# State-space stage: where the two exponentials and the exponent products of a couple stand in their queues

## Chip, cores and metric

The kernel runs on one core of one Trainium2 chip. The metric is the device time of one execution in microseconds: 11845.85 us, the median of three runs (11845.09 to 11861.82).

## What is computed

The reference is a chain of six layers over x of shape 8 x 64 x 32 x 32: a twelve-deep selective state-space block, a convolutional attention layer, and four attention and expert layers. The change touches only the first, which for each of the 12 parameter sets runs

```
A = -exp(A_log)
delta, Bm, Cm = split(x @ dbc_w.T, [32, 48])
delta = softplus(delta @ dtp_w.T + dtp_b)
h_t = exp(delta_t * A) * h_(t-1) + delta_t * Bm_t * x_t      # 64 channels x 16 states
y_t = sum over the states of h_t * Cm_t
return y + x * D
```

once forward (on xf) and once backward (on xb) over 1024 tokens, with xf and xb softplus projections of the normalized input, and then adds (x1 + x2) * z + skip, z = silu(xp).

## The kernel before

Two images go together (128 partitions, two times 64 channels), so there are 4 pairs, and 12 layers times 4 pairs make 48 **turns**, one parametrized loop body with the first and the last turn written apart. A turn has 32 **units** k: two directions, two halves of the 1024 tokens, and 8 groups of states in each. A unit has one exponential of 128 x 1024, two scans of 128 x 512 and one product with C. Two units make a **couple** c = k // 2.

Every engine runs its own program in order and waits for semaphores; the place in the program text is the place in the queue. For a couple and its units the steps are:

- `exponents(t, c)` on TensorE (L286 and L289, here X(c)): 16 matmuls that fill both `ring` PSUM tiles, one for each unit of the couple. It waits until both tiles have been read (`e_read`), so for both exponentials of couple c - 1.
- `decay(t, k)` on ScalarE (L428, here D(k)): dA = exp of ring[k % 2]. It waits for X of its couple and, as there are four dA tiles, for scan k - 4.
- `inputs(t, k)` on TensorE (L304, here B(k)): one matmul into one of two B_ps banks; it waits for scan k - 2.
- `scan(t, k)` on VectorE (L691): needs D(k) and B(k), and the product of unit k - 8 (eight h tiles).
- `output_part` on GpSimd (L602), or `output_aside` on VectorE (L699) for k in 3, 6, 15, 17, 20, 24: hC = h * C. It waits for scan k and for y of couple (k - 4) // 2 (four hC tiles).
- `add_y(t, c)` on TensorE (L313, here y(c)): issued in unit 2 * (c + 3), three couples later.
- `scale_y` on VectorE (L710) after each fourth couple.

In between lie the **jobs**, the small matrix products of this and the next turn (normalization, projections, softplus arguments, rows of B and C). Each is a product into the single bank `pp` on TensorE and a reading of it on ScalarE (for comb0 and comb1 on VectorE); a job's product waits until the job before it has been read. Two tables give the unit of each job: `front` (rest1_0 in unit 1, rest1_1 in 3, rest0_0 in 22, rest0_1 in 24) comes at the unit's start, `back` (one job in nearly every unit) at its end. On ScalarE `early` and `between` follow: work on whole tiles at fixed units, such as Exp and Ln of the softplus in units 15, 17, 20 and 26, the table change and Silu in unit 9, and `rates`, the exponential of A_log for the next turn, in unit 29. The first exponent products of the next turn need rates. GpSimd's own work of that kind is also placed by unit.

The order within a unit before: on TensorE front job, B(k + 1), then y in even units and X(c + 2) in odd ones, back job. On ScalarE front job, D(k + 2), back job, early, between. SyncE fetches the C rows for each couple and, once a turn, the parameters (L240).

Of the kernel before, what the change touches and what calls it, by code (L numbers as in the profile page):

```python
# [58 lines left out]
def ssm_stage(nc, x_in, params, consts, selectors, c_rows, x_sb, t_sb):  # L59
# [8 lines left out]
    UNITS = 2 * NST  # L68
    COUPLES = UNITS // 2
# [7 lines left out]
    front = {1: "rest1_0", 3: "rest1_1", 22: "rest0_0", 24: "rest0_1"}  # L77
# [9 lines left out]
    def serial(body, name, last=False):  # L87

        if isinstance(body, int) and body < 0:
            return opening.index(name) + 1  # L90
        i = (own_jobs if last else everything).index(name)
        missing = isinstance(body, int) and body == 0 and i < everything.index("comb0")
        return body * FULL + len(opening) + i + (1 if missing else 0)
# [19 lines left out]
    with ExitStack() as ctx:  # L113
# [46 lines left out]
        def ge(engine, sem_, value):  # L160

            if not isinstance(value, int) or value > 0:
                engine.wait_ge(sem_, value)

        def vec(col):
            return par[:, col:col + 1]

        def strip(i):
            return slice(i * STRIP, i * STRIP + STRIP)
# [7 lines left out]
        def unit(k):  # L177

            d, hh, jq, b = k // NST, k // GROUP % 2, k % GROUP // 2, k % 2
            return d, hh if d == 0 else 1 - hh, jq, b  # L180
# [24 lines left out]
        with nc.Block() as block:  # L205
# [53 lines left out]
            def _(pe):  # L259
# [13 lines left out]
                def exponents(t, c, opened=False):  # L273

                    if c >= COUPLES:
                        t, c = t + 1, c - COUPLES
                    d, half, jq, _ = unit(2 * c)
                    ge(pe, e_read, t * UNITS + 2 * c)
                    if c == 0:
                        pe.wait_ge(pool_ahead, pool_a.after("q0", t))  # L280
                        pe.wait_ge(act_ahead, act_a.after("rates", t))
                    elif c == COUPLES // 2:
                        pe.wait_ge(pool_ahead, pool_a.after("delta1", t))
                        pe.wait_ge(pool_early, pool_e.after("q1", t))
                    for s in range(4):
                        M(ring[s // 2][:, halves[s % 2]], rates[strip(s), jq * P:(jq + 1) * P], delta[d][strip(s), halves[half]],  # L286
                          start=True, stop=False)
                    for s in range(4):
                        made = M(ring[s // 2][:, halves[s % 2]], stack[strip(s), :], q[d][strip(s), halves[half]],  # L289
                                 start=False, stop=True)  # L290
                        if s % 2 == 1:
                            made.then_inc(e_made, 1)

                def inputs(t, k, last):

                    if k >= UNITS:
                        t, k = t + 1, k - UNITS
                    d, half, jq, b = unit(k)
                    if k == 0:
                        pe.wait_ge(job_read, serial(t - 1, "low0_1"))  # L300
                    elif k == NST:
                        pe.wait_ge(job_read, serial(t, "low1_1", last))
                    ge(pe, scanned, t * SCANS + 2 * (k - 2) + 2)
                    M(B_ps[k % 2][:, :], sel[:, 2 * jq + b, :], Bpart[d][:, halves[half]], start=True, stop=True).then_inc(b_made, 1)  # L304
# [19 lines left out]
                def own(t, name, last):  # L324

                    begin(t, name, last)
                    if name[:3] == "BC1":
                        product(par[:, W_BC:W_BC + P], u[1][:, in_half(name)])
                    elif name[:5] == "rest1":
                        take_off(0)  # L330
                    elif name[:4] == "low1":
                        take_off(1)
                    elif name[:2] == "sk":
                        pe.wait_ge(act_ahead, act_a.after("w_d", t))
                        M(pp[:, :], w_d[:, :], u[0][:, in_half(name)], start=True, stop=False)
                        M(pp[:, :], w_d[:, :], u[1][:, in_half(name)], start=False, stop=True).then_inc(job_made, 1)
                    elif name == "comb0":
                        combine(t - 1, 0)
                    elif name == "comb1":
                        combine(t, 1)  # L340
# [32 lines left out]
                def job(t, name, first, last):  # L373

                    if name is None:
                        return
                    if name in opening:
                        if not last:
                            ahead(t + 1, name)
                    elif not (first and name == "comb0"):  # L380
                        own(t, name, last)

                def turn(t, first, last):

                    for k in range(UNITS):
                        c = k // 2
                        job(t, front.get(k), first, last)
                        if not (last and k + 1 >= UNITS):
                            inputs(t, k + 1, last)
                        if k % 2 == 0:  # L390
                            if c >= LATE:
                                add_y(t, c - LATE)
                            elif not first:
                                add_y(t - 1, c - LATE + COUPLES)
                        elif not (last and c + 2 >= COUPLES):
                            exponents(t, c + 2)
                        job(t, back.get(k), first, last)

                pe.wait_ge(loaded, 64)
# [16 lines left out]
            def _(act):  # L416
# [5 lines left out]
                def decay(t, k):  # L422

                    if k >= UNITS:
                        t, k = t + 1, k - UNITS
                    act.wait_ge(e_made, t * UNITS + k + 1)
                    ge(act, scanned, t * SCANS + 2 * (k - DECAYS) + 2)
                    A(dA[k % DECAYS][:, :], ring[k % 2][:, :], ACT.Exp, scale=-1.0).then_inc(e_read, 1)  # L428
# [84 lines left out]
                def between(t, k):  # L513

                    if k == 8:
                        act.wait_ge(job_read, serial(t - 1, "var_1"))
                        A(rstd[:, :], rstd[:, :], ACT.Exp, scale=-0.5).then_inc(act_ahead, 1)
                    elif k == 11:
                        act.wait_ge(pool_ahead, pool_a.after("xhat", t))
                        A(xn[:, :], xn[:, :], ACT.Identity, bias=vec(V_LB), scale=vec(V_G)).then_inc(act_ahead, 1)  # L520
                    elif k == 12:
                        A(w_d[:, :], ident, ACT.Copy, scale=vec(V_D)).then_inc(act_ahead, 1)
                    elif k == 15:
                        logarithm(t, "cf", 0)
                    elif k == 17:
                        logarithm(t, "cb", 1)
                    elif k == 20:
                        logarithm(t, "dt0", 0)
                    elif k == 25:
                        act.wait_ge(pool_ahead, pool_a.after("dx0", t))  # L530
                        if not (isinstance(t, int) and t == 0):
                            act.wait_ge(pool_early, pool_e.after("q1", t - 1))
                        scale_log(0).then_inc(act_ahead, 1)
                    elif k == 26:
                        logarithm(t, "dt1", 1)
                    elif k == 29:
                        A(rates[:, :], par[:, W_ALOG:W_ALOG + QUADS * P], ACT.Exp).then_inc(act_ahead, 1)

                def early(t, k, first, last):
# [12 lines left out]
                def job(t, name, last):  # L552

                    if name is None or name[:4] == "comb":
                        return
                    if name in opening:
                        if not last:
                            ahead(t + 1, name)
                    else:
                        own(t, name, last)  # L560

                def turn(t, first, last):

                    for k in range(UNITS):
                        job(t, front.get(k), last)
                        if not (last and k + 2 >= UNITS):
                            decay(t, k + 2)
                        job(t, back.get(k), last)
                        early(t, k, first, last)
                        if not last:  # L570
                            between(t + 1, k)
# [1791 lines left out]
UNITS, UNIT = (4, 3), 4  # L2363
# [1144 lines left out]
```

## Time and profile before

| | before |
|---|---|
| median of the runs | 11845.85 us |
| the profiled execution | 11793.07 us |
| its span | 11791.3 us |
| mean granted TensorE clock | 0.854 |
| PE busy | 8602.3 us, 73% |
| DVE busy | 6852.8 us, 58% |
| ACT busy | 5255.3 us, 45% |
| POOL busy | 5988.6 us, 51% |

PE is TensorE, PEld its weight loads, DVE VectorE, ACT ScalarE, POOL GpSimd, SP SyncE. The page gives busy times of the whole span and, in 40 slices of it, how busy each engine was in tenths. The state-space stage takes slices 3 to 26. A share of busy time says little where an engine has gaps between short pieces of work; there the waits view tells whom an engine waited for, and the timeline in which order. The releaser that a row names is the one that came last by the profile.

### The profile page before, as it was taken

The numbers are of one execution on the slowest core, as the hardware profiler recorded it, in microseconds if no ns is written. First come the engines' busy times: TensorE is split into PE (matmuls) and PEld (weight loads), VectorE is DVE, ScalarE is ACT, GpSimd is POOL, SyncE is SP. The second block draws the span as 40 slices with busy tenths as digits, with TensorE's granted clock in tenths as the row PEclk, the third lists the DMA queues.
The fourth block names the chain that finished last, engine by engine and source line by source line (L and its number), as shares of the span: only waits on it lengthen the run. The fifth ranks groups of instructions, "written<-read, shape, count | busy, mean of one in ns | idle before, by whom it ended". The sixth has DMA issues, their size and how long they took to land. (4 is left out here: it accounts for less than half of the span.)

```text
span 11791.3 us, 141133 instructions
## 1 busy us (share of the span) xinstructions
PE 8602.3 (73%) x46087; PEld 3568.3 (30%) x46087; DVE 6852.8 (58%) x7530; ACT 5255.3 (45%) x7189; POOL 5988.6 (51%) x3431
## 2 busy tenths in 40 slices
PE   0167777777777777777777777797997899997469
PEld 0022222222222222222222222232333677775432
DVE  8646666666666666666666666633775555552334
ACT  0054554545455544555554445322764355442124
POOL 0045555555555555555555555534001777776027
PEclk9578888888888888888888888887997899996569
DMA  0112222222222222222222222200001222221012
GB/s 8 30 55 63 65 63 63 65 63 63 65 65 63 65 65 63 65 65 65 65 65 63 65 63 65 70 4 9 1 1 7 38 27 27 27 27 13 4 50 89
DMA packets 258964, 561.47 MB, mean 48 GB/s; under 512 B 102018, under 2 KB 125570, under 8 KB 256434
## 3 DMA queue, kind: packets, MB, share of 16 engines
q1 hardware_dynamic: 211538, 540.50, 16.4%
q0 software_dynamic: 47136, 17.04, 3.3%
q8 instruction: 189, 3.10, 0.1%
q14 instruction: 101, 0.83, 0.0%
HBM read 504.92 MB, written 50.92 MB: 47 GB/s over the span
## 5 line engine op out<-in xcount | busy, mean ns | idle before, releaser
L602 POOL TENSOR_TENSOR hC<-h,Cb 128x1024 f32<-128x1024 f32 x1248 | 3008.1, 2427 | 2688.4 <-PE y_ps L313 2678.1
L691 DVE TENSOR_TENSOR_SCAN h<-dA,B_ps 128x512 f32<-128x512 f32 x1536 | 1772.2, 1203 | 1365.9 <-PE B_ps L304 1182.4
L286 PE MATMUL ring<-delta,rates 32*128 32x512 f32 x6144 | 1109.2, 797 | 1635.5 <-ACT dA L428 1591.3
L691 DVE TENSOR_TENSOR_SCAN h<-dA,h,B_ps 128x512 f32<-128x512 f32 x1536 | 1858.2, 1261 | 495.6 <-PE B_ps L304 431.2
L428 ACT ACTIVATE dA<-ring 128x1024 f32<-128x1024 f32 x1536 | 1540.5, 1017 | 539.1 <-PE ring L289 528.3
L2773 POOL DMA_INDIRECT g_got<-scratch_node,g_idx x1152 | 1147.1, 996 | 359.9 <-issue 350.7
L2823 PE MATMUL g_pick<-g_third,g_hot 128*128 128x256 bf16 x10752 | 1263.6, 275 | 0.0
L289 PE MATMUL ring<-q,stk 32*128 32x512 f32 x6144 | 1152.3, 828 | 0.0
L2823 PEld LDWEIGHTS g_pick<-g_third,g_hot 128*128 128x128 bf16 x10752 | 1020.1, 98 | 206.3 <-issue 81.4
L286 PEld LDWEIGHTS ring<-delta,rates 32*128 32x128 f32 x6144 | 270.5, 206 | 2088.3 <-ACT dA L428 1846.3
L313 PE MATMUL y_ps<-hC,stk 128*32 128x512 f32 x6144 | 847.5, 625 | 4.1 <-POOL hC L602 4.1
L2869 ACT ACTIVATE g_hot<-g_fill 128x512 bf16<-128x512 f32 x896 | 485.8, 594 | 653.9 <-PE g_fill L2806 652.2
L2934 DVE COPY_PREDICATED g_pick<-g_bits,g_pick 128x512 f32<-128x512 int32 (+3 forms) x896 | 369.1, 412 | 540.0 <-PE g_pick L2823 516.0
L304 PE MATMUL B_ps<-Bpart,sel 96*128 96x512 bf16 x1536 | 615.8, 401 | 23.5 <-DVE h L691 23.3
L1464 ACT ACTIVATE g_both<-g_ab 128x1024 f32<-128x1024 f32 x512 | 497.1, 1023 | 215.3 <-PE g_ab L1386 214.8
L289 PEld LDWEIGHTS ring<-q,stk 32*128 32x128 f32 x6144 | 415.0, 245 | 484.9 <-issue 484.9
L2618 POOL DMA_INDIRECT scratch_place<-r_adst,start_idx x64 | 62.9, 983 | 917.1 <-DVE r_adst L2653 897.9
L699 DVE TENSOR_TENSOR hC<-h,Cb 128x1024 f32<-128x1024 f32 x288 | 514.4, 1786 | 0.0
L1386 PE MATMUL g_ab<-g_query,g_key 32*128 32x512 f32 x2048 | 498.6, 636 | 9.5 <-ACT g_both L1464 9.5
L1522 DVE TENSOR_REDUCE g_mrow<-g_top 128x1 f32<-128x1024 f32 x256 | 313.4, 1224 | 233.5 <-PE g_top L1414 224.3
L2249 PE MATMUL o_ps<-o_con,o_key 128*128 128x128 f32 x224 | 50.6, 420 | 451.5 <-DVE o_key L2302 370.2
L1414 PE MATMUL g_top<-g_plain,g_key 32*128 32x512 f32 x1024 | 313.6, 690 | 71.3 <-DVE g_mrow L1522 69.4
(514 smaller groups left out, 13042.8 us busy)
## 6 DMA issues: line engine op xcount, KB each, us to landing
Cb<-scratch_c_rows SPq DMA_DIRECT2D x3072, 128.0 KB, 2.7
eb_share<-scratch_gate_rows SPq DMA_DIRECT2D x128, 256.0 KB, 3.5
par<-in_ssm SPq DMA_DIRECT2D x48, 643.5 KB, 3.9
scratch_edge<-g_out SPq DMA_DIRECT2D x64, 384.0 KB, 2.3
g_got<-scratch_node,g_idx POOLq DMA_INDIRECT x1152, 2.6
scratch_c_rows<-rows SPq DMA_DIRECT2D x192, 64.0 KB, 2.4
scratch_place<-s_zero SPq DMA_DIRECT2D x4, 1024.0 KB, 10.7
g_tgt<-scratch_place SPq DMA_DIRECT2D x1, 4096.0 KB, 15.4
```

The lines of the kernel that those rows point to most:

```text
L286: M(ring[s // 2][:, halves[s % 2]], rates[strip(s), jq * P:(jq + 1) * P], delta[d][strip(s), halves[half]], start=True, stop=False)
L289: made = M(ring[s // 2][:, halves[s % 2]], stack[strip(s), :], q[d][strip(s), halves[half]], start=False, stop=True)
L304: M(B_ps[k % 2][:, :], sel[:, 2 * jq + b, :], Bpart[d][:, halves[half]], start=True, stop=True).then_inc(b_made, 1)
L313: added = M(y_ps[strip(s), :], stack[:, 0:STRIP], hC[(2 * c + s // 2) % OUTS][:, halves[s % 2]], start=c % 4 == 0, stop=c % 4 == 3)
L428: A(dA[k % DECAYS][:, :], ring[k % 2][:, :], ACT.Exp, scale=-1.0).then_inc(e_read, 1)
L602: G.tensor_tensor(in_two(hC[k % OUTS]), in_two(hst[k % STATES]), spread(k), ALU.mult).then_inc(prod_ready, 1)
L691: V.tensor_tensor_scan(out[:, ::step], dA[k % DECAYS][:, halves[dh]][:, ::step], B_ps[k % 2][:, ::step], begin, ALU.mult, ALU.add).then_in ...
L699: V.tensor_tensor(in_two(hC[k % OUTS]), in_two(hst[k % STATES]), spread(k), ALU.mult).then_inc(aside_ready, 1)
L1386: last = M(pair_ps[h][:, halves[branch]], key[p % 3][rows, j * P:(j + 1) * P], query[p % 3][rows, halves[half]], start=True, stop=True)
L1464: A(both[g % 2][:, h, :, :].rearrange("p a t -> p (a t)"), pair_ps[h][:, :], ACT.Exp).then_inc(exped, 1)
L2773: nc.gpsimd.indirect_dma_start(out=got[g][:, j, :], out_offset=None, in_=node_tbl, in_offset=Off(ap=idx[b % 2][:, at + j:at + j + 1], axis ...
L2823: last = nc.tensor.matmul(to, ones[:, q, v, k, :], third[part][:, v * RESTS:(v + 1) * RESTS, :].rearrange("p r f -> p (r f)"), start=(v == ...
```

## The change

ScalarE issues the exponentials of units k + 2 and k + 3 together at the start of each even unit k, ahead of that unit's front job, instead of one in each unit between front and back job. TensorE issues X(c + 2) at the start of the odd unit, ahead of B(k + 1) and of the front job; and in all units B(k + 1) goes ahead of the front job. ScalarE computes `rates` in unit 28 instead of 29. No instruction is added or removed.

```diff
@@ tensor engine, turn()
                     for k in range(UNITS):
                         c = k // 2
-                        job(t, front.get(k), first, last)
+                        if k % 2 == 1 and not (last and c + 2 >= COUPLES):
+                            exponents(t, c + 2)
                         if not (last and k + 1 >= UNITS):
                             inputs(t, k + 1, last)
+                        job(t, front.get(k), first, last)
                         if k % 2 == 0:
                             if c >= LATE:
                                 add_y(t, c - LATE)
                             elif not first:
                                 add_y(t - 1, c - LATE + COUPLES)
-                        elif not (last and c + 2 >= COUPLES):
-                            exponents(t, c + 2)
                         job(t, back.get(k), first, last)
@@ scalar engine, between()
                         logarithm(t, "dt1", 1)
-                    elif k == 29:
+                    elif k == 28:
                         A(rates[:, :], par[:, W_ALOG:W_ALOG + QUADS * P], ACT.Exp).then_inc(act_ahead, 1)
@@ scalar engine, turn()
                     for k in range(UNITS):
+                        if k % 2 == 0 and not (last and k + 2 >= UNITS):
+                            decay(t, k + 2)
+                            decay(t, k + 3)
                         job(t, front.get(k), last)
-                        if not (last and k + 2 >= UNITS):
-                            decay(t, k + 2)
                         job(t, back.get(k), last)
                         early(t, k, first, last)
```

## Rows read from the trace of the kernel before

**Rows 1.** Page, parts 1 and 2: busy time, and granted clock in 40 slices.
```profile
PE 8602.3 (73%) x46087; PEld 3568.3 (30%) x46087; DVE 6852.8 (58%) x7530; ACT 5255.3 (45%) x7189; POOL 5988.6 (51%) x3431
...
PEclk9578888888888888888888888887997899996569
```

**Rows 2.** Instructions of L240: durations in ns, first and last start in us.
```profile
L240 SPq DMA_DIRECT2D par<-in_ssm x47: 355/365/380, 662.5 to 7332.4; - x47
```

**Rows 3.** Windows, ten turns: length, busy PE, PEld, DVE, ACT, POOL, clock, DMA.
```profile
2000.00:3450.00 1450.00, 1038.79 (x4819) 308.83 (x4811) 889.75 (x760) 726.69 (x919) 848.50 (x360) 0.87 0.22 64
```

**Rows 4.** Waits, the same ten turns: us in total, times, longest us.
```profile
POOL hC L602 <- PE y_ps L313: 562.2, 120, 7.6
...
PE ring L286 <- ACT dA L428: 337.8, 130, 4.9
DVE h L691 <- PE B_ps L304: 315.5, 123, 8.6
```

**Rows 5.** Timeline of PE, one couple: start, duration, line, out<-in, idle before.
```profile
3620.14 1.14 PE L286 MATMUL ring<-delta,rates 32*128 32x512 f32 x8 [2.05 <-ACT dA L428]
...
3622.61 2.08 PE L267 MATMUL pp<-xp,par 128*128 128x512 f32 x2
3624.47 0.59 PE L304 MATMUL B_ps<-Bpart,sel 96*128 96x512 bf16 x1
3624.99 1.07 PE L313 MATMUL y_ps<-hC,stk 128*32 128x512 f32 x8
...
3631.29 1.73 PE L286 MATMUL ring<-delta,rates 32*128 32x512 f32 x8 [3.90 <-ACT dA L428]
```

**Rows 6.** Timeline of ACT, the same couple and one D pair later.
```profile
3624.72 0.69 ACT L433 ACTIVATE sq<-pp,par 128x512 f32<-128x512 f32 x1 [4.63 <-PE pp L267]
...
3626.02 1.06 ACT L439 ACTIVATE sq<-sq 128x1024 f32<-128x1024 f32 x1
...
3628.16 1.00 ACT L428 ACTIVATE dA<-ring 128x1024 f32<-128x1024 f32 x1
...
3630.20 1.03 ACT L428 ACTIVATE dA<-ring 128x1024 f32<-128x1024 f32 x1
...
3639.47 1.92 ACT L428 ACTIVATE dA<-ring 128x1024 f32<-128x1024 f32 x2
```

**Rows 7.** Timeline of PE, a couple at the full clock (X(14)).
```profile
3671.88 1.14 PE L286 MATMUL ring<-delta,rates 32*128 32x512 f32 x8 [1.38 <-ACT dA L428]
...
3673.81 1.13 PE L267 MATMUL pp<-u,w_dt 128*128 128x512 f32 x2
3674.78 0.38 PE L304 MATMUL B_ps<-Bpart,sel 96*128 96x512 bf16 x1
3675.09 1.07 PE L313 MATMUL y_ps<-hC,stk 128*32 128x512 f32 x8
```

**Rows 8.** Groups by line, ten turns: busy us, mean ns, idle before.
```profile
L691 DVE TENSOR_TENSOR_SCAN h<-dA,h,B_ps 128x512 f32<-128x512 f32 x320 | 387.3, 1261 | 106.3 <-PE B_ps L304 91.2 <-ACT dA L428 15.1
...
L449 ACT ACTIVATE digit<-pp 96x512 bf16<-96x512 f32 x40 | 23.7, 592 | 0.5
...
L444 ACT ACTIVATE lr<-dx,stk 128x1024 f32<-128x1024 f32 x20 | 22.9, 1143 | 0.0
```

**Rows 9.** Timeline of PE: the first of the three product pairs of comb1.
```profile
3692.36 1.12 PE L320 MATMUL pp<-t_sb,con 128*128 128x512 f32 x2
```

**Rows 10.** Timeline of ACT: unit 9 to its D, and xn in unit 11.
```profile
3593.80 0.28 ACT L485 ACTIVATE w_dt<-pp 128x128 f32<-128x128 f32 x1 [3.89 <-PE pp L351]
...
3597.76 1.02 ACT L428 ACTIVATE dA<-ring 128x1024 f32<-128x1024 f32 x1
...
3606.34 1.23 ACT L520 ACTIVATE xc<-xc,par 128x1024 f32<-128x1024 f32 x1
```

**Rows 11.** Timeline of PE: the start of X(15).
```profile
3682.66 2.09 PE L286 MATMUL ring<-delta,rates 32*128 32x512 f32 x8 [4.94 <-ACT dA L428]
```

**Rows 12.** Products hC of VectorE: ns min/median/max, first and last start.
```profile
L699 DVE TENSOR_TENSOR hC<-h,Cb x288: 1191/2098/3123, 673.4 to 7557.1; 128x1024 f32<-128x1024 f32 x144
```

## Prediction, made before the changed kernel was run

> **What bounds the kernel now.** I read the page first: no engine is full (PE 73%, DVE 58%, ACT 45%, POOL 51%), and the granted clock in the state-space stage stands at 0.8 to 0.9 [rows 1]. The chain of waits on the page ends in the last stage and tells nothing of this one. Next, one turn: the parameter load of L240 comes once a turn, the first at 662.5 and the last at 7332.4, 46 turns apart, so a turn is 145.0 us and the 48 turns hold about 6,960 of the 11,791 us [rows 2]. Ten turns by engine: DVE 89.0 us of 145.0, POOL 84.9, ACT 72.7, PE 103.9 at a granted clock of 0.87 [rows 3]. So this stage waits, and the waits view says on what: PE's exponent products (X) wait 33.8 us a turn for the exponentials (D, L428), DVE's scans wait 31.6 us for the B bank, and POOL 56.2 us for y [rows 4]. POOL's wait has slack: an output buffer that add_y(c) frees is needed two couples later.
>
> The timeline shows the loop in which PE and ACT take turns. X(9) starts at 3620.14; cf_1 follows at 3622.61; then B at 3624.47, y at 3624.99, cb_0 and one more B, after which PE is idle 3.90 us until D ends at 3631.23 and X(10) starts at 3631.29 [rows 5]. ACT meanwhile: cf_1 at 3624.72, its Exp and Ln from 3626.02, the even D only at 3628.16, then cb_0 (L433, L434), and the odd D, to the end of the row at 3630.20 [rows 6]. X(10) needs both D. So one couple walks through X, the odd job, the odd unit's ACT work, a D, the even job's ACT work, a second D. And the B of the next odd unit stands behind X on PE, which is why DVE waits for B: that wait is a result, not the cause.
>
> **The change part by part.** Durations at the full clock, from start to start: X to the job behind it 3673.81 - 3671.88 = 1.93, that job 0.97, B 3675.09 - 3674.78 = 0.31, y's row 1.07, of which 1.0 before the next can start [rows 7]. From a product's end to ACT 0.1; two D in a row 1.92 (the last row of [rows 6]), and 0.06 to X, from D's end at 3631.23 to 3631.29 [rows 5, 6].
>
> 1. ACT: D(2c+3) goes from unit 2c+1 to the start of unit 2c, ahead of that unit's jobs. All 16 couples; no instruction is added. The even job's ACT work leaves the path from X to X: it now runs behind both D while PE does the next X. That is 1.3 us for a pair of L433 and L434, 3.4 with Exp and Ln [rows 6].
> 2. What the moved D waits for: X(c+1) is done with D(2c+2) anyway, and scan(2c-1), as there are four dA tiles. In ACT's queue behind it stand the jobs of unit 2c, and PE waits for these through the one pp bank. Scan(2c-1) is two scans of an earlier couple: a scan pair of a unit is 2.45 us [rows 8], and scans 2c and 2c+1 start about 2.4 us after X(c+1) and end 7.3 after it, while the D that needs them come in the next couple at its X + 4. Cost 0, cover about 2.5 us of DVE lag; without it each us of lag is a us of couple.
> 3. PE: X(c+2) goes in front of B(2c+2). B(2c+2), and scan(2c+2) with it, comes 2.0 us later (3.7 at the lower clock). What hides it is that the scan's readers (D four units on, POOL, B two units on) come a couple later. Cost 0 while DVE keeps up; the bound is 2.0 x 16 = 32 us a turn if nothing hid it. I take 0, since DVE has 56 us idle a turn [rows 3].
> 4. PE: B before the front jobs (units 1, 3, 22, 24). B is 0.3 and the job waits for ACT's 0.59 digit [rows 8]: 0, at most 4 x 0.3. But rest0 (units 22, 24) on ACT now stands behind both D, and low0 behind it stands ahead of X: two couples get about 1 us longer than they would be otherwise (in the sum).
> 5. rates moves from unit 29 to 28: it must be there before X(16), which now opens unit 29. 0.6 us, behind D(30), D(31). In the sum.
> Nothing on SP, POOL or DVE moves. Their queues see the same order, sooner.
>
> New period of a couple, X to X, at the full clock, is the longer of two paths. ACT's: X 1.93 + B 0.31 + odd job J + 0.10 + odd ACT work A + both D and the hand-over 1.98 = 4.3 + J + A. PE's: 1.93 + 0.31 + J + 0.31 + 1.0 + even job = 3.55 + J + even job. With J 0.96 unless told:
> - units 1 and 3 (rest1, digit 0.59, low1, 0.59 [rows 8]): J 1.4, A 0.6: 6.3 twice
> - 5 (xc_1), then comb0 on PE, three pairs like the 1.12 us one [rows 9], 2.7: PE's path, 7.2
> - 7 (var_0 and lr, 1.14 [rows 8], A 1.7): 7.0
> - 9 (fold J 0.7; the two table loads and z, 3593.80 to 3597.76, A 3.96 [rows 10]): 9.0
> - 11 (sk_1, two pairs, J 1.8; xn 1.23 [rows 10] and a copy of 0.5, A 1.7): 7.8
> - 13 (xp_1, A 0.6): 5.9
> - 15 and 17 (A 3.44, as in [rows 6]): 8.7 twice
> - 19 (A 1.2): 6.5
> - 21 and 23 (A 1.1, and rest0, low0 behind the D, 1.0): 7.4 twice
> - 25 (A 1.2 + 1.0): 7.5
> - 27 (the Ln of dt1 in unit 26 holds the D and rates): 6.2; 29 (comb1 on PE): 6.2; 31: 5.3, by DVE (4.9 of scans and some of its backlog)
>
> Sum 113.4 us. To it comes the lower clock. In the rows X after an idle PE of 3.9 us or 2.05 us turns slow within itself or behind it: X to job 2.47 and a job of 2.08 against 1.93 and 1.13 [rows 5, 7]; after 4.94 us the first half of X takes 2.09 against 1.14 [rows 7, 11]. A wholly slow X and job cost 1.9 + 1.0. In the new order five couples have 2 to 4 us of idle PE before X (behind units 9, 15, 17, 25, 27), where now 13 couples of 16 wait for D, 2.6 us on average [rows 4]. Five at 2.0 us each is 10; with 0 to 20 as bounds. DVE's and POOL's catching up, 2 (0 to 8). **Turn: 113.4 + 10 + 2 = 125.4 us**, 19.6 less than 145.0; x48 = 941. The same sum for the order before gives, for the couple of [rows 5]: 2.47 + 1.86 + 0.1 + 3.44 + 0.9 + 1.2 + 1.0 = 11.0 against the 11.15 seen, so I trust the method.
> The profiled execution took 11793.1 us, the median 11845.9, 0.45% more. 11,793 - 941 = 10,852; times 1.0045 = **10,900 us**.
>
> The page weighed against this. DVE's own products (L699, two SBUF inputs, six a turn) take 1191 ns at best, 2098 in the median and 3123 at most [rows 12]: they grow where POOL works at the same time, and in a shorter turn POOL is busy 68% instead of 59%. At the maximum for all six DVE gets 6 x (3.12 - 1.77) = 8 us more, 97 of 125; that is the 8 above. The Trainium skill ("SBUF — State Buffer", the section with the single rule on the shared port pair) has a DVE operation with two SBUF inputs and a GpSimd operation that reads SBUF exclude each other for the whole instruction. By that each could take 1.19 + 2.35 = 3.5 us, an estimate, and the turn would be 2 us longer than by the row.
>
> **The rivals.**
> - The clock recovers wholly. For it: X(14), with 1.38 us of idle PE before it, ran at full clock [rows 7]. Against: about 3 us of idle PE or more stay in three couples. Turn 113.4 + 2 to 4 = 117; 11,793 - 28 x 48 = 10,449, 10,500 at the median. The Trainium skill ("TensorE: Matmul & The Clock Gate", part 1) says that the default state is the throttled one and that activity releases it, which points this way; this rival doesn't need it.
> - The clock gains nothing and DVE and POOL get in the way: + 17 and + 6, turn 136; 11,410. For it: with 68 to 71% busy both have bursts (POOL has six products in a row at the turn's end). Against: two couples of slack.
> - No gain: D(2c+3) waits for DVE, and the ACT work that it holds up costs what it frees. It needs DVE a couple behind all the time; with 89 of 145 us busy nothing shows it. 11,850.
> - Slower. PE has less idle but all of its work lies denser, and the clock falls to its lower level for most of the turn. PE's work at full clock is 16 X x 1.93 + 32 B x 0.31 + 16 y x 1.0 + 18 jobs x 0.96 + 12 for the rest = 86 us; at half the clock 172, and PE is the bound. It decides from a low share of 0.69 (86 x 1.69 = 145); the granted 0.87 is a share of 0.26 [rows 3]. At all low: + 27 x 48 = 13,140. Against it: rows show the low level behind idle PE alone.
>
> **How the numbers follow.** Forecast (turn 119 to 132) 0.65; full clock (under 119) 0.13; clock and contention (132 to 142) 0.14; no gain 0.03; slower 0.05. The range reaches to part of both neighbours: turn 118 (bounds 0 for the clock, + 5) and 133.5 (bounds 20 and 0, or 12 and 8): 10,545 and 11,290. A measurement of this kernel tells 0.2% from nothing. Faster by more 0.92, same 0.03, slower 0.05.
>
> **What would show it.** L240 every 125 us. In the timeline two D back to back in every couple, with X directly behind them or behind the even job. The wait of X for D falls from 33.8 us a turn to 15 to 25, the scans' wait for B from 31.6 to about 15, now behind X. Granted clock 0.90 or more. X(7), X(10), X(11) still with 3 us or more of idle PE before them (z, and the two Ln). Wrong: if ACT's D waits for DVE's scans by more than 5 us a turn (step 2), if y waits for POOL by more than 5 us a turn, or if X stays slow in ten couples (the clock term).

## Result and profile after

The changed kernel took 10,518.6 us in the median of four runs (10,405.9 to 10,532.6) beside 11,851.8 us: the ratio is 0.886, with a 95% interval of 0.880 to 0.891. It is 11.4% faster, by 1,333 us where 946 were forecast (10,900 from 11,845.9). The forecast was 10,900 us and its range began at 10,545, so the time lies 26 us outside it, on the fast side. The profiled execution took 10,405.9 us; the other three lie at 10,512 to 10,533 us, 1.1% above it.

The page of the changed kernel: busy time, granted clock, and the groups with the two waits of before. VectorE's and GpSimd's lines have moved by one, so L603 and L692 are L602 and L691 of before.

```profile
PE 7929.2 (76%) x46087; PEld 3421.0 (33%) x46087; DVE 6997.1 (67%) x7530; ACT 5220.4 (50%) x7189; POOL 6148.6 (59%) x3431
...
PEclk8579999999999999999999998789969999985579
...
L603 POOL TENSOR_TENSOR hC<-h,Cb 128x1024 f32<-128x1024 f32 x1248 | 3138.8, 2530 | 1179.9 <-PE y_ps L313 1122.4
L692 DVE TENSOR_TENSOR_SCAN h<-dA,B_ps 128x512 f32<-128x512 f32 x1536 | 1760.9, 1201 | 732.3 <-PE B_ps L304 732.2
```

The clock digits of the stage are 9 where [rows 1] have 8, and the stage ends some slices earlier. The parameter load, which comes once a turn, gives the turn, as in [rows 2]:

```profile
L240 SPq DMA_DIRECT2D par<-in_ssm x47: 355/365/379, 661.6 to 6003.8; - x47
```

(6003.8 - 661.6) / 46 = 116.1 us, 28.9 us less than 145.0. Times 48 this is 1,387 us, all of the 1,387 us between the two profiled executions (11,793.1 and 10,405.9). The windows view of ten turns (length, busy time of PE, PEld, DVE, ACT and POOL, granted clock, DMA) and the waits view of the same stretch:

```profile
2000.00:3161.00 1161.00, 908.34 (x4804) 280.86 (x4802) 913.38 (x758) 716.63 (x917) 877.56 (x359) 0.96 0.28 80
```

```profile
POOL hC L603 <- PE y_ps L313: 243.7, 119, 6.0
DVE h L692 <- PE B_ps L304: 228.3, 120, 5.9
...
PE ring L286 <- ACT dA L428: 150.3, 99, 4.2
...
PE ring L286 <- ACT rates L537: 20.8, 10, 2.2
...
ACT dA L428 <- DVE h L692: 19.9, 10, 2.2
...
PE pp L267 <- DVE t_sb L714: 12.9, 10, 1.3
```

Against [rows 3, 4]: the granted clock went from 0.87 to 0.96, and PE is busy 90.8 us a turn instead of 103.9 with the same matmuls. X waits 15.0 us a turn for D instead of 33.8, the scans 22.8 instead of 31.6 for B (about 15 was forecast), POOL 24.4 instead of 56.2 for y. Three small waits beside these: X for rates 2.1 us a turn, D for a scan 2.0, and a job's product for VectorE's reading of pp 1.3.

The couple of [rows 5, 6], X(9) to X(10), in the changed kernel. PE, then ACT:

```profile
3028.06 1.14 PE L286 MATMUL ring<-delta,rates 32*128 32x512 f32 x8 [0.34 <-ACT dA L428]
...
3029.99 0.39 PE L304 MATMUL B_ps<-Bpart,sel 96*128 96x512 bf16 x1
3030.22 1.02 PE L267 MATMUL pp<-xp,par 128*128 128x512 f32 x2
...
3032.60 1.13 PE L267 MATMUL pp<-xp,par 128*128 128x512 f32 x2
3036.70 1.14 PE L286 MATMUL ring<-delta,rates 32*128 32x512 f32 x8 [2.97 <-ACT dA L428]
```

```profile
3031.28 0.69 ACT L433 ACTIVATE sq<-pp,par 128x512 f32<-128x512 f32 x1 [2.12 <-PE pp L267]
...
3032.58 1.06 ACT L439 ACTIVATE sq<-sq 128x1024 f32<-128x1024 f32 x1
...
3034.72 1.92 ACT L428 ACTIVATE dA<-ring 128x1024 f32<-128x1024 f32 x2
3036.53 0.69 ACT L433 ACTIVATE soft<-pp,par 128x512 f32<-128x512 f32 x1
```

Cf_1 goes through PE and ACT, both D follow at 3034.72 in one row, and X starts 0.06 us after them. Cb_0's product was made at 3032.60, but ACT reads it only at 3036.53, beside X: it is off the path. The couple takes 8.64 us (8.7 in the working) instead of 11.15.

### The profile page after: what moved, and what is told of

Same layout as the page of the kernel before. It is cut to its first block and busy times, and to the rows that moved or that the text cites. A ratio compares the mean times of both kernels' runs of the same rounds, so it can differ in the third digit from the quotient of the medians.

```text
span 10404.1 us, 141133 instructions
## 1 busy us (share of the span) xinstructions
PE 7929.2 (76%) x46087; PEld 3421.0 (33%) x46087; DVE 6997.1 (67%) x7530; ACT 5220.4 (50%) x7189; POOL 6148.6 (59%) x3431
## 5 line engine op out<-in xcount | busy, mean ns | idle before, releaser
L603 POOL TENSOR_TENSOR hC<-h,Cb 128x1024 f32<-128x1024 f32 x1248 | 3138.8, 2530 | 1179.9 <-PE y_ps L313 1122.4
L692 DVE TENSOR_TENSOR_SCAN h<-dA,B_ps 128x512 f32<-128x512 f32 x1536 | 1760.9, 1201 | 732.3 <-PE B_ps L304 732.2
L692 DVE TENSOR_TENSOR_SCAN h<-dA,h,B_ps 128x512 f32<-128x512 f32 x1536 | 1849.2, 1260 | 478.1 <-PE B_ps L304 363.0
L428 ACT ACTIVATE dA<-ring 128x1024 f32<-128x1024 f32 x1536 | 1482.4, 1019 | 345.2 <-PE ring L289 238.9
L286 PE MATMUL ring<-delta,rates 32*128 32x512 f32 x6144 | 957.0, 694 | 842.4 <-ACT dA L428 734.5
L289 PE MATMUL ring<-q,stk 32*128 32x512 f32 x6144 | 885.3, 648 | 0.0
L313 PE MATMUL y_ps<-hC,stk 128*32 128x512 f32 x6144 | 820.7, 606 | 4.1 <-POOL hC L603 4.1
L700 DVE TENSOR_TENSOR hC<-h,Cb 128x1024 f32<-128x1024 f32 x288 | 681.2, 2365 | 0.0
L304 PE MATMUL B_ps<-Bpart,sel 96*128 96x512 bf16 x1536 | 579.5, 393 | 56.5 <-DVE h L692 56.4
L289 PEld LDWEIGHTS ring<-q,stk 32*128 32x128 f32 x6144 | 346.8, 204 | 394.8 <-issue 394.8
L304 PEld LDWEIGHTS B_ps<-Bpart,sel 96*128 96x128 bf16 x1536 | 140.3, 96 | 860.0 <-issue 588.0
```

Source lines behind the costliest of these rows:

```text
L313: added = M(y_ps[strip(s), :], stack[:, 0:STRIP], hC[(2 * c + s // 2) % OUTS][:, halves[s % 2]], start=c % 4 == 0, stop=c % 4 == 3)
L603: G.tensor_tensor(in_two(hC[k % OUTS]), in_two(hst[k % STATES]), spread(k), ALU.mult).then_inc(prod_ready, 1)
L692: V.tensor_tensor_scan(out[:, ::step], dA[k % DECAYS][:, halves[dh]][:, ::step], B_ps[k % 2][:, ::step], begin, ALU.mult, ALU.add).then_in ...
L700: V.tensor_tensor(in_two(hC[k % OUTS]), in_two(hst[k % STATES]), spread(k), ALU.mult).then_inc(aside_ready, 1)
```

## Experiments

The runs below were made in three sessions, each on a chip of its own and with the kernel before beside them: the first four runs below; then the gate, the smaller fill, both together and the fill in the kernel before; then the larger fill, ScalarE's half with it, and rates in unit 29. Ratios are to the kernel before of the same session. All of the reference is computed in every run.

**The changed kernel again.**

> The changed kernel again, as the base for the runs beside it and for a second trace of it. Expected: 10,520 us, as in the median, and in the trace a turn of 116 to 118 us. The trace at hand came from an execution of 10,406 us with a granted clock of 0.901; the others had 0.889. If the difference of 1% is the clock's, this trace shows more slow X than that one, and nothing else that is longer.

Measured 10,408 us, ratio 0.881 (0.879 to 0.883), turn 116.0 us. The trace was that of the first one, couple for couple. The 10,520 us that were expected did not come: the four runs lie at 10,395 to 10,422. See also the run with rates in unit 29 below.

**ScalarE's half alone.** TensorE's turn is that of the kernel before:

```diff
 # PE, turn(), against the changed kernel
-if k % 2 == 1 ...: exponents(t, c + 2)
-inputs(t, k + 1, last)
-job(t, front.get(k), first, last)
+job(t, front.get(k), first, last)
+inputs(t, k + 1, last)
 if k % 2 == 0: add_y(...)
+elif ...: exponents(t, c + 2)
```

> The ScalarE half alone: both D first in the even unit and rates in unit 28, TensorE in the order of before (front job, B, then X in the odd unit). Theory (the gain is the even job's ACT work leaving the path from X to X): nearly all of the gain stays, turn 114 to 118 us, 10,400 to 10,620 us; X behind B costs 0.3 us only where PE is the path, and gives 0.3 us to the odd job. Rival (X in front of the B bank carries the gain): half of it or more goes, over 11,100 us.

Measured 10,461 us, 0.885 (0.884 to 0.887), turn 117.6 us. Nearly the whole gain is here. It is 0.5% slower than the whole change in the same session, but at a granted clock of 0.93 in ten turns where the whole change has 0.96, so this run does not settle what X directly behind B costs (see the larger fill below).

**TensorE's half, with one D in each unit.**

```diff
 # ACT, turn(), against the changed kernel
-if k % 2 == 0 ...: decay(t, k + 2); decay(t, k + 3)
+if not (last and k + 2 >= UNITS): decay(t, k + 2)
 job(t, front.get(k), last)
```

> The TensorE half, with ScalarE as before in what counts: one D in each unit, at its start (ahead of the front job, as X now stands ahead of it), the second D behind the even unit's jobs. Theory: the path from X to X still holds the even job's ACT work, and B stands on it as well, 0.3 us a couple: turn 144 to 150 us, 11,800 to 12,100 us. Rival (X in front of B carries the gain): under 11,200 us.

Measured 12,169 us, 1.030 (1.027 to 1.032), 3% slower than before. L240, ten turns in the windows view, and two waits of them:

```profile
L240 SPq DMA_DIRECT2D par<-in_ssm x47: 355/365/380, 665.0 to 7721.2; - x47
```

```profile
2000.00:3534.00 1534.00, 1083.38 (x4817) 323.73 (x4810) 931.11 (x759) 725.39 (x920) 864.46 (x360) 0.83 0.20 61
```

```profile
DVE h L691 <- PE B_ps L304: 591.1, 149, 7.0
...
PE ring L286 <- ACT dA L428: 392.8, 140, 5.2
```

A turn of 153.4 us. The sign is as the theory had it, but the turn is 3 to 9 us longer than the 144 to 150 expected: X ahead of B, without the pair of D, makes the scans wait 59.1 us for B, X still waits 39.3 us for D, and PE spends more of it at the lower level (granted clock 0.83 in these ten turns, 0.87 before). The reordering on TensorE is no gain of its own. The run also has each D ahead of the front job and rates in unit 28, which were not tried by themselves.

**Two dA tiles.** `DECAYS` 4 to 2 in the changed kernel.

> The changed kernel with two dA tiles instead of four, so that D(2c+5) waits for scan(2c+3), which itself stands behind X(c+2) and B. This is the rival of no gain made true: the scans of a couple come into the path from X to X: X and B 2.4, two scan pairs 4.8, D 1.0 and 0.1 = 8.3 us a couple, 133 a turn, and with DVE's own products (six) and the y scalings (four) between them about 140 to 146 us, 11,550 to 11,850 us, with ACT's D waiting for DVE's scans in most couples. If four tiles hide nothing (the scans were not near the path), the time stays at 10,520.

Measured 12,828 us, 1.086 (1.083 to 1.089): slower than the kernel before, far beyond the forecast. Ten turns of 165.1 us:

```profile
DVE h L692 <- PE B_ps L304: 698.0, 159, 6.6
...
ACT dA L428 <- DVE h L692: 423.7, 222, 7.0
PE ring L286 <- ACT dA L428: 391.4, 130, 6.9
```

D waits for scans 42.4 us a turn, where four tiles have 2.0. The expectation, 140 to 146 us a turn, had put only the odd D behind the scans. Both wait, as the timeline of ACT shows (two D, then the job queued behind them):

```profile
3984.48 1.02 ACT L428 ACTIVATE dA<-ring 128x1024 f32<-128x1024 f32 x1 [0.51 <-DVE h L692]
3989.88 1.02 ACT L428 ACTIVATE dA<-ring 128x1024 f32<-128x1024 f32 x1 [4.38 <-DVE h L692]
...
3995.83 0.69 ACT L483 ACTIVATE sq<-pp,con 128x512 f32<-128x512 f32 x1 [4.92 <-PE pp L267]
```

Part of the loss is the clock: it is 0.83 in these turns, and the 16 X of a turn take 48.9 us on average over the trace where they take 35.4 with four tiles. So this change rests on the couple of slack that four dA tiles give; with two, the same order is slower than the order before with four. The order before was not run with two tiles, so what two tiles cost by themselves stays open.

**VectorE's gate(0) ahead of scan(7).** In the changed kernel the couple of unit 7 takes 8.38 us; 7.0 was forecast. PE and DVE there:

```profile
2996.25 0.39 PE L304 MATMUL B_ps<-Bpart,sel 96*128 96x512 bf16 x1
2997.94 1.13 PE L267 MATMUL pp<-sq,con 128*128 128x512 f32 x2 [1.30 <-DVE t_sb L714]
```

```profile
2991.82 3.25 DVE L700 TENSOR_TENSOR hC<-h,Cb 128x1024 f32<-128x1024 f32 x1
2994.99 2.32 DVE L692 TENSOR_TENSOR_SCAN h<-dA,B_ps 128x512 f32<-128x512 f32 x2
2997.23 0.66 DVE L714 TENSOR_TENSOR t_sb<-t_sb,pp 128x512 f32<-128x512 f32 x1
```

The pp bank holds comb0 until gate(0) (L714) has read it, and that stands behind DVE's own product and a scan pair.

```diff
 # DVE, turn()
+if k == 7 and not first: dve.wait_ge(job_made, serial(t, "comb0", last)); gate(0)
 scan(t, k)
 ...
-elif k == 7 and not first: ...; gate(0)
```

> The changed kernel with VectorE's gate(0) ahead of scan(7) instead of behind it. In the trace of the changed kernel TensorE's var_0 waits 1.3 us a turn for gate(0) to read comb0 from pp, and gate(0) stands behind scan(6), VectorE's own product (3.25 us there) and scan(7). Theory: this is the whole excess of the couple of unit 7 (8.38 us against 7.0 forecast), so it goes: turn 116.1 to about 114.9, 55 us less, 10,350 us beside a changed kernel of 10,410. Rival: the couple is long by lr (L444) and its wait for GpSimd's dx; then the time stays.

The couple fell as expected: X(5) to X(6) is 3018.37 - 3011.54 = 6.83 us.

```profile
3011.54 1.14 PE L286 MATMUL ring<-delta,rates 32*128 32x512 f32 x8
...
3018.37 1.14 PE L286 MATMUL ring<-delta,rates 32*128 32x512 f32 x8 [0.74 <-ACT dA L428]
...
3027.09 1.81 PE L286 MATMUL ring<-delta,rates 32*128 32x512 f32 x8 [2.75 <-ACT dA L428]
```

The time did not: 10,452 us, 0.884 (0.882 to 0.885), turn 116.9. In the same trace X(7), X(0) and X(13) run at the lower clock more often (X(7) 3.3 us on average against 2.5), with the same 2.75 us of idle PE before X(7). That session had no unchanged copy beside it, and X(7) differs from session to session as well (last experiment), so the trace shows where the saved 1.5 us went, to X at the lower clock, and not that the edit sent it there. The pair of runs below, of one session, is the better evidence.

**Repeated matmuls in idle time of PE.**

```diff
 # PE, against the changed kernel: the same product again, ahead of the one that counts
+cb_0: two more;  sk_0: one more pair;  B(19): eight more
```

> The changed kernel with matmuls repeated into the bank that they fill anyway (two more of cb_0, a second pair of sk_0, eight more of B(19)), so that TensorE is idle about 1 to 2 us less before X(7), X(10) and X(11), and nothing waits longer. Theory (idle TensorE before X brings the lower clock): X(10) and X(11) fall from 3.4 to about 2.0 us, X(7) from 2.5 to 2.0, turn 116.1 to about 112.5, 10,230 to 10,290 us. Rival (these X are slow for another reason): the X stay at 3.4 us and the time does not fall, or rises by up to 1% for the added work.

Measured 10,302 us, 0.871 (0.869 to 0.872), turn 113.7. X(10) and X(7) came to 2.00 us, X(11) to 2.47 on average (3.4, 2.5 and 3.5 in the changed kernel's first trace, in that order), with more work on PE. The time is just above the expected 10,230 to 10,290.

> Both of the edits of this set in the changed kernel: they touch different couples, so both savings should add: turn 111.3 us, about 10,180 us. If the clock's recovery is not tied to the idle time, 10,350.

Both edits: 10,294 us, 0.870 (0.869 to 0.872), turn 113.6, in the session of the fill alone (10,302): no difference, where 10,180 was expected. X(5)'s couple is 6.8 us long, and X(11) is back at 3.3 us on average, from 2.47.

> The changed kernel with more repeated matmuls: two of cb_0 and a pair of sk_0 as before, now sixteen of B(19) and six of B(29). The smaller fill left X(11) with 2.51 us of idle TensorE before it and slow in a third of the turns (2.47 us on average), and X(0) behind 2.24 us slow in some. Theory (idle time before X brings the lower clock): X(11) and X(0) come to 2.0 us, turn 113.7 to about 112.3, 10,235 us beside 10,300. Rival (the lower clock moves on to another place of the turn as it did for X(13) in the fill and for X(7) with the gate moved): the time stays within 30 us of the smaller fill.

Sixteen of B(19), six of B(29): 10,274 us, 0.868 (0.866 to 0.869), turn 113.2. Ten turns of it, and X(11), which had 4.12 us of idle PE before it and a first half of 2.09 us in the changed kernel:

```profile
2000.00:3132.00 1132.00, 957.20 (x5126) 308.42 (x5124) 919.21 (x762) 720.11 (x920) 870.51 (x361) 1.00 0.28 83
```

```profile
2973.78 3.62 PE L305 MATMUL B_ps<-Bpart,sel 96*128 96x512 bf16 x16
...
2979.39 1.14 PE L286 MATMUL ring<-delta,rates 32*128 32x512 f32 x8 [0.78 <-ACT dA L435]
```

The granted clock of these ten turns is 1.00. Over the whole trace the 16 X of a turn take 32.5 us, where 16 at the full clock take 32.0 and the changed kernel has 35.4, so this is nearly the turn with the lower clock taken out. The time lies between what the theory expected (10,235) and the smaller fill's 10,302: X(11) and X(0) came to 2.0 us, while X(13), X(14) and X(15) still run slow in some turns.

**The same in the kernel before.** B of each even unit seven times, right before X.

```diff
 # PE, inputs(), against the kernel before
+for _ in range(6 if k % 2 == 0 else 0): M(B_ps[k % 2], ..., start=True, stop=True)
 M(B_ps[k % 2], ..., start=True, stop=True).then_inc(b_made, 1)
```

> The kernel before, with B of each even unit issued seven times instead of once (into the same bank), just ahead of X, where TensorE waits for D: 1.3 to 2.6 us more of work in idle time, and the scan of that unit later by as much. It measures what the lower clock alone costs in the old order. Theory: X falls from 2.8 us on average towards 2.0 to 2.3, and the turn from 145 to 134 to 139 us, 11,300 to 11,550 us, with D, and all other waits, in the order of before. If the gain of the change was in the order alone, the time stays at 11,810 or rises.

Measured 11,522 us, 0.974 (0.972 to 0.976), turn 139.8 us, just outside the expected range in the turn (134 to 139) and inside it in the time. Nothing in the order was changed and six matmuls were added in each couple, and the old order gained 5.2 us a turn: the 16 X of a turn take 38.4 us instead of 43.8. X's wait for D fell from 33.8 to 17.2 us a turn, as the added matmuls stand where PE waited. The windows view of ten turns, and two X:

```profile
2000.00:3398.00 1398.00, 1159.23 (x5780) 380.74 (x5780) 895.01 (x760) 726.00 (x919) 848.33 (x361) 0.94 0.23 67
```

```profile
3519.21 2.09 PE L286 MATMUL ring<-delta,rates 32*128 32x512 f32 x8 [2.61 <-ACT dA L430]
...
3541.18 1.14 PE L286 MATMUL ring<-delta,rates 32*128 32x512 f32 x8 [3.02 <-ACT dA L430]
```

The idle time just before X does not decide it alone: X(12) ran fast after 3.02 us, X(10) slow after 2.61. The trace of the kernel before had shown the same. This X(2) is slow behind 1.38 us (1.91 us for its first half), and the X(14) of [rows 7] is fast behind 1.38 us (1.14):

```profile
3556.38 1.91 PE L286 MATMUL ring<-delta,rates 32*128 32x512 f32 x8 [1.38 <-ACT dA L428]
```

**ScalarE's half with the larger fill.**

> The ScalarE half alone (TensorE in the order of before) with the same repeated matmuls. It takes the clock out of the comparison of the two orders. From the fast executions of each couple in the traces, X to X at the full clock sums to 112.4 us a turn in the changed kernel and to 111.0 us with the ScalarE half alone (the couple of unit 7 takes 6.7 us there against 8.4, that of unit 31 6.2 against 4.5). Theory: TensorE's half of the change is worth nothing or costs 1%: 10,180 to 10,240 us. Rival (X in front of B is worth the 0.5% that the first comparison showed): 10,290 or more.

Measured 10,246 us, 0.866 (0.864 to 0.867), the best of all, turn 112.6. In the same session the full change with the same fill had 10,274 us, 0.868 (0.866 to 0.869): the intervals overlap, though every run of the one is below every run of the other. The clock is not quite out of this comparison, as ScalarE's half with the fill still runs X(14) at 3.0 us on average (granted clock 0.98 against 1.00). TensorE's half of the change is within 0.3% of nothing, and rather a cost.

**rates in unit 29.**

> The changed kernel with the exponential of A_log back in unit 29 of ScalarE. No job stands in unit 28 or 29 behind it, so it keeps its place in ScalarE's queue between D(31) and D(32). Theory: the place in the text changes nothing in the queue, 10,410 to 10,450 us, no difference. If it does matter, X(0) waits longer for rates (2.2 us a turn now) and the time rises by 0.3 us a turn or more, 15 us.

Every engine's instructions are in the order of the changed kernel. It took 10,468 us, 0.884 (0.883 to 0.886), and a turn of 117.2, where the same order gave 10,408 and, in the first measurement, 10,519. Its four runs here lie within 15 us. X(7) is slow more often than in the traces of 116 us (3.0 us on average against 2.5).

## Why the prediction was wrong

**Right: what bounded the kernel, and step 1.** The path from X to X was X, the odd job, ACT's odd work and the D, with the even job's ACT work on it. The couples of the changed kernel follow the working, X to X, in the order of units 1, 3 ... 31 (median of a couple over the turns of the trace):

```
worked out  6.3  6.3  7.2  7.0  9.0  7.8  5.9  8.7  8.7  6.5  7.4  7.4  7.5  6.2  6.2  5.3
measured    6.1  6.1  7.2  8.4  8.7  7.9  5.8  8.6 10.3  8.1  7.3  7.1  7.5  5.8  6.2  4.5
```

The three that stand out are unit 7 (the gate) and units 17 and 19 (X(10) and X(11) at the lower clock). ScalarE's half alone gives 0.885 where the whole gives 0.881 to 0.886.

**Right: step 2**, the moved D costs next to nothing with four dA tiles (2.0 us a turn of waiting for scans, and 165 us a turn with two tiles). **Step 3**, X in front of B costs at most 0.3% where D come in pairs (the two runs with the larger fill); in the other order of ACT it goes with a loss of 3%. **Step 4**, the 7.4 us of units 21 and 23 came out at 7.3 and 7.1.

**Step 5 was wrong in its reason.** It said that rates had to move. No other ScalarE work stands between the pair of D in unit 28 and the pair in unit 30, so the move changes no queue, and the trace with rates in unit 29 has ScalarE's instructions in the same order.

**Missed: the wait for gate(0).** The working of the couple of unit 7 had only ACT behind the pp bank. It is 1.3 us a turn in its couple; with it removed beside the fill the times cannot be told apart (10,294 and 10,302 us), while X(11) was slow again.

**Wrong: the term for the lower clock**, "five at 2.0 us each is 10". The turn at a clock of 1.00 is 113.2 (the larger fill), so the term is 116.1 - 113.2 = 2.9 us in the profiled execution, and 4.0 in the execution of 117.2. By X's own length it is 35.4 - 32.0 = 3.4 us. The order before had far more of it, 43.8 - 32.0 = 11.8 us in X alone: of the 28.9 us a turn that the change saved, 8.4 are X's shorter time, and PE's whole busy time fell by 13.1. I had kept five slow couples, as if a couple's idle time settled its X; in the trace only X(10) and X(11) are slow in most turns and X(7) in some, and X(0) and X(15) run fast behind 2.2 and 1.7 us. More matmuls in the idle time raised the clock in either order (0.96 to 1.00, and 0.87 to 0.94); what exactly decides it for one X stays open. The Trainium skill ("TensorE: Matmul & The Clock Gate", part 1), by which activity releases the throttle, pointed to such a recovery, and the trace, with 0.96 where 0.87 was, agrees. The rival of the recovered clock had a chance of 0.13. By the turn, 116.1 us where it had "under 119", it is what came, though the clock recovered to 0.96 and not wholly; by the time, 10,519 lies 19 us from its 10,500.

**Wrong: "DVE's and POOL's catching up, 2".** The measured sum shows none: without the clock and the gate the couples come to 113.2 - 1.3 = 111.9, below the 113.4 worked out. In the profiled execution the clock's 10 became 2.9, the 2 became 0 and 113.4 became 113.2: 9.3 of the 125.4 us, times 48 = 446 us, which takes the 10,852 to 10,406. The median stands 1.1% above the profiled execution here, not 0.45%: 65 us more, hence 10,519. These slower runs have a granted clock of 0.887 to 0.891 where the profiled one has 0.901, and no trace of them was kept. If all of their 113 us lie in the 48 turns, the clock's term is about 5 us in them, an estimate.

**The range** took for its low end a turn of 118: the clock's bound of 0, but still 5 us of catching up, whose own bound was 0. With both at their ends it would have been 113.4, 11,793 - 31.6 x 48 = 10,276, or 10,320 at the median, and the time would have been inside.

**POOL's products** in the kernel before (busy us, mean ns), and **DVE's own products** now (ns min/median/max):

```profile
L602 POOL TENSOR_TENSOR hC<-h,Cb 128x1024 f32<-128x1024 f32 x1248 | 3008.1, 2427 | 2688.4 <-PE y_ps L313 2678.1
```

```profile
L700 DVE TENSOR_TENSOR hC<-h,Cb x288: 1192/2773/3366, 671.1 to 6190.1; 128x1024 f32<-128x1024 f32 x144
```

The median rose from 2098 to 2773 and the maximum from 3123 to 3366 [rows 12], while POOL's products got longer too (2530 ns mean against 2427). By the Trainium skill ("SBUF — State Buffer", the single rule) such a VectorE product and a GpSimd product exclude each other for the whole instruction, and the longest would be about 3.5 us, an estimate; the trace's 3.37 agrees. DVE's busy time rose with it (91.3 us a turn from 89.0); the couples' sum shows no cost of it in the turn.

## What to carry to other kernels

Where two engines hand work back and forth in order, write down the path from one iteration's start to the next, item by item; the item that no one needs this time is what to move, and here that one move on ScalarE was the gain. Before moving a wait forward, count the buffers behind it: four tiles made it free, two made the kernel slower than it was. And where TensorE runs below its full clock, the clock is a term of its own that can take back a saving elsewhere, as the gate's beside the fill, or add to it, as the 8.4 of the 28.9 us here: judge such an edit by the granted clock as well as by its own couple.

## What was not expected of the hardware

Useless matmuls in TensorE's idle time make the kernel faster: 1.9% in the changed kernel (10,274 against 10,468 us in one session, for the same order without them), 2.6% in the kernel before. The order of the changed kernel took 10,408, 10,468 and 10,519 us in three sessions; within the later sessions its runs agree within 0.3%, and in the first the profiled execution stands 1.1% below the others. The traces of 116.0 and 117.2 us a turn differ chiefly in how often X(7) meets the lower clock. They are also from different chips, so whether the chip or something else decides it stays open, and so does a comparison of edits of less than 1% that were not in the same session.
